# Wide cross-attention of a perceiver: TensorE's work regrouped into row, column and whole-array phases

## The chip, the cores and the metric

The kernel runs on one core of one Trainium2 chip. The metric is the device time of one execution in microseconds. The engines named below are TensorE (PE; its weight loads are listed apart as PEld), VectorE (DVE), ScalarE (ACT), GpSimd (POOL) and SyncE (SP, which here only issues DMAs). PE multiplies a stationary operand of up to 128x128, loaded first, with a moving operand of up to 512 columns. An operand pair that spans only 64 rows (a "row tile") or only 64 output columns (a "column tile") leaves half the array to another one.

## What is computed

The program is a two-layer perceiver: cross-attention, self-attention and experts, twice. The change lies in the first cross-attention alone, here called the wide attention: 4 batches, 256 queries, 4096 context rows, 16 heads of 64.

```python
q = (xn @ w_q).reshape(B, SQ, NUM_HEADS, DIM_HEAD)
k, v = jnp.split(context @ w_kv, 2, axis=-1)
scores = jnp.einsum('bqhd,bkhd->bhqk', q * SCALE, k)
attn = jax.nn.softmax(scores, axis=-1)
out = jnp.einsum('bhqk,bkhd->bqhd', attn, v).reshape(B, SQ, INNER)
```

All of it has float32 accuracy. The context, the key weights, the keys and the queries are each held as two float32r parts, a high one and the low rest, and a product of two such pairs is three matmuls (high x high, high x low, low x high). float32r matmuls take one pass; the weighing of the values is in plain float32, for which the profile counts two matmul records to an instruction.

## The kernel before

`wide_attention` (from L223) works through G = 32 groups, one per batch and pair of heads (PAIRS = 8). A group has CH = 32 chunks of 128 context rows, or CG = 8 blocks of 512. One loop index t counts pairs of chunks: ST = 16 steps to a group, a = t // ST and st = t % ST, 512 steps in all. Each engine has the same loop with its own order written out by hand, and semaphores join them.

Two steps of the PE loop, t odd and t even, issue:

- `weigh` twice (L505 on): probabilities x values of four chunks, in column tiles, the two heads beside each other (L511);
- `maximum` (L489): 128 queries x 512 keys of both heads in two row tiles, high parts alone, into the two-bank tile `ps_m`; DVE reduces it (L678) to the row maxima that the next group will subtract;
- `scores` (L531, L535): `ql` x high keys in row tiles, two heads at once, then a whole-array matmul that does the other two products at once. For this the tile `keys[i][h]` holds one head's high keys in its own 64 rows and the low keys in the other 64 rows, and `qh` is stored twice. They accumulate on a bank of `ps_s` into which ACT has first copied the negative maximum (L606, `initial`); ACT then takes the exponent (L614, `exponents`) into the ring `probs` of R = 8 chunks. There are BANKS = 3 such banks;
- `project_keys` (L450) on odd t: a 512-row block of keys for the next group, 6 whole-array matmuls of 512 columns into `ps_k`. ACT copies the high part (L589), DVE subtracts for the low part (L667), each once per head;
- a second `maximum` and `scores`, and `project_values` (L476) on even t: 12 whole-array matmuls of 256 columns into the bank `ps_v`, copied by DVE (L674). One run of 16 such units serves two groups; the list V_STEPS spreads it over 28 steps, so that one double step in eight has none and some have more.

Once a group PE adds `turn_maximum` (L499, whole array) and `denominator` (L518, column tiles). POOL adds the probabilities up into `acc` (L750, L753), 31 additions to a group. DVE divides (`copy_out`, `divide`: L694, L698, L702).

The context must also be split into its parts. A batch has 8 blocks and there are 32 in all. A block is fetched into `land` (L351), ACT makes the high part (L580, `split`), DVE the low part (L649, `split_low`) and SP stores it to `ctx_split` (L357), from which the key and value projections read it again (L367 and after). The first 8 blocks are split in a preamble before the loop, in which PE also projects the first group's keys and values. The other 24 are split one per group, for a = 0 to 23: in the loop before, ACT does it at the end of st == 4, and DVE at the end of st == 5, after that step's other work.

Of the kernel before, what the change touches and what calls it, by code (L numbers as in the profile page):

```python
# [24 lines left out]
P = 128  # L25
B = 4
SQ = 256
# [195 lines left out]
def wide_attention(nc, ctxT, w_kv, q_high, q_low, ctx_split, w_split, o_out, ident, ones):  # L223
# [10 lines left out]
    ST = CH // 2  # L234
    LAST = ST * G
    BANKS = 3
    SUMS = CH - 1
    BLOCKS = B * CG
    with nc.cleanup_on_exit(), ExitStack() as stack:
# [7 lines left out]
        keys = [[s.sb(f"keys{i}{h}", [P, SK], F32R) for h in range(2)] for i in range(2)]  # L247
        values = s.sb("values", [P, CH, 2 * P])
        probs = s.sb("probs", [P, R, 2 * SQ])
        acc = s.sb("acc", [P, 2 * SQ])  # L250
        w_stage = [probs[:, 2 * i:2 * i + 2, :].rearrange("p a (k j n) -> p a k j n", k=KD, j=2).bitcast(F32R) for i in range(2)]
        w_land = [probs[:, 4 + i, :].rearrange("p (k j n) -> p k j n", k=KD, j=2) for i in range(2)]
        qh = [s.sb(f"qh{i}", [P, 2, SQ], F32R) for i in range(3)]
# [8 lines left out]
        v_land = acc[:, :].rearrange("p (k n) -> p k n", k=KD)  # L262
# [4 lines left out]
        ps_v = s.ps("ps_v", [P, 512])  # L267
# [22 lines left out]
        V_STEPS = [20 + 2 * n for n in range(12)] + [43, 44, 45, 46]  # L290

        def key_block(t):

            n = CG + (t + 3) // 2
            return n if t % 2 and n < G * CG else None

        def max_unit(t):

            n = t + 1
            return (1 + n // ST, n % ST // 2, n % 2) if 1 + n // ST < G else None  # L300

        def value_unit(t):

            for q in (t // 32, t // 32 + 1):
                if 1 <= q < QUADS and t - 32 * (q - 1) in V_STEPS:
                    return q, V_STEPS.index(t - 32 * (q - 1))
            return None
# [6 lines left out]
        def _(sp):  # L314
# [22 lines left out]
            def queries(g):  # L337
                if g >= 3:
                    sp.wait_ge(s_ready, (g - 2) * CH)
                rows, cols = slice(g % PAIRS * P, (g % PAIRS + 1) * P), slice(g // PAIRS * SQ, (g // PAIRS + 1) * SQ)  # L340
                for half in range(2):
                    sp.dma_start(qh[g % 3][half * DH:(half + 1) * DH, :, :].bitcast(F32),
                                 q_high[rows, cols].rearrange("(h d) n -> d h n", h=2)).then_inc(q_in[g % 3], 16)
                sp.dma_start(ql[g % 3][:, :].bitcast(F32), q_low[rows, cols]).then_inc(q_in[g % 3], 16)

            def fetch(n):
                if n >= 2:
                    sp.wait_ge(low_ready, n - 1)
                if n == 2:
                    sp.wait_ge(opened, 1)  # L350
# [48 lines left out]
            for t in range(-2, LAST):  # L399
                a, st = t // ST, t % ST  # L400
                kb = key_block(t - 1)
                if kb is not None and kb + 2 < G * CG:
                    key_context(kb + 2)
                unit = value_unit(t - 1)
                if unit is not None and unit[1] % 2 and CG * unit[0] + unit[1] // 2 + 2 < QUADS * CG:
                    value_context(CG * unit[0] + unit[1] // 2 + 2)
                if t in (4, 8):
                    value_context(CG + t // 4 - 1)
                if t >= 0 and st == 1 and 3 <= a + 2 < G:
                    queries(a + 2)  # L410
                if t >= 0 and st == 6 and a < BLOCKS - CG:
                    store(a + CG)
                if t >= 0 and st == 7 and a + CG + 2 < BLOCKS:
                    fetch(a + CG + 2)
                if t >= 0 and st == 8 and a:
                    leave(a - 1)
                if t >= 0 and st == 12 and a + 3 < G:
                    key_weights(a + 3)
                if t >= 32 and t % 32 == 15 and t // 32 + 1 < QUADS:
                    value_weights(t // 32 + 1)  # L420
# [4 lines left out]
        def _(pe):  # L425
            def open_banks():
                pe.wait_ge(land_in[0], 16)
                for i in range(BANKS):
                    ins = pe.matmul(ps_s[i][:, :], ident[:, :], land[0][:, 0, :], start=True, stop=True)
                ins.then_inc(opened, 1)  # L430

            def project_keys(kb):
# [12 lines left out]
                if kb:  # L445
                    pe.wait_ge(kl_ready, 2 * kb)
# [8 lines left out]
            def project_values(q, hb, turns):  # L455
                vb = CG * q + hb // 2
                if q == 0:
                    source = stage[vb % 2]
                    pe.wait_ge(high_ready, vb + 1)
                    pe.wait_ge(low_ready, vb + 1)  # L460
                    if hb == 0:
                        pe.wait_ge(first_ready, 2)
                else:
# [4 lines left out]
                    pe.wait_ge(wide_ready, turns)  # L468
                if q or hb:
                    pe.wait_ge(v_ready, 2 * CG * q + hb)  # L470
                for i in range(2):
                    cols = slice((hb % 2 * 2 + i) * P, (hb % 2 * 2 + i + 1) * P)
                    n = 0
                    for c in range(KD):
                        for part, of in ((0, 0), (1, 0), (0, 1)):
                            ins = pe.matmul(ps_v[:, i * 256:(i + 1) * 256], source[:, of, c, cols], w_v[:, part, c, :],  # L476
# [4 lines left out]
            def maximum(g, k, half):  # L481
                if k == 0 and half == 0:
                    pe.wait_ge(q_in[g % 3], 48 * (g // 3 + 1))
                pe.wait_ge(kh_ready, (g * CG + k + 1) * 2)
                if g or k or half:
                    pe.wait_ge(m_taken, (g * CG + k) * 2 + half)
                for h in range(2):
                    r = slice(h * DH, (h + 1) * DH)
                    ins = pe.matmul(ps_m[:, h, :], qh[g % 3][r, h, half * P:(half + 1) * P],  # L489
                                    keys[g % 2][h][r, k * 512:(k + 1) * 512], start=True, stop=True)  # L490
                ins.then_inc(m_done, 1)

            def turn_maximum(g):
                pe.wait_ge(neg_ready, g + 1)
                pe.wait_ge(v_ready, 2 * CG + sum(value_unit(t) is not None for t in range(ST * g - 1)))
                for h in range(2):
                    for half in range(2):
                        col = h * SQ + half * P
                        ins = pe.matmul(ps_v[:, col:col + P], m_neg[:, 2 * half + h, :], ident[:, :], start=True, stop=True)  # L499
                ins.then_inc(mT_done, 1)  # L500

            def weigh(u):
                a, hb = u // ST, u % ST
                pe.wait_ge(exp_done, 2 * u + 2)
                pe.wait_ge(v_ready, 2 * CG * (a // 2) + hb + 1)  # L505
                if hb == 0 and a:
                    pe.wait_ge(o_copied, a)
                for c in (2 * hb, 2 * hb + 1):
# [6 lines left out]
            def denominator(a):  # L515
                pe.wait_ge(summed, (a + 1) * SUMS)
                for h in range(2):
                    ins = pe.matmul(ps_o[h * DH:(h + 1) * DH, SQ:2 * SQ], ones[:, 0:DH], acc[:, h * SQ:(h + 1) * SQ],  # L518
# [3 lines left out]
            def scores(t):  # L522
                a, c = t // ST, t % ST * 2
                n = 2 * t
                if c == 0:
                    pe.wait_ge(kl_ready, 2 * CG * (a + 1))
                pe.wait_ge(init_done, n + 2)
                for i in range(2):
                    for h in range(2):
                        r = slice(h * DH, (h + 1) * DH)  # L530
                        pe.matmul(ps_s[(n + h) % BANKS][:, i * SQ:(i + 1) * SQ], keys[a % 2][h][r, (c + i) * P:(c + i + 1) * P],  # L531
                                  ql[a % 3][r, :], start=False, stop=False, skip_group_check=True)
                for h in range(2):
                    for i in range(2):
                        ins = pe.matmul(ps_s[(n + h) % BANKS][:, i * SQ:(i + 1) * SQ], keys[a % 2][h][:, (c + i) * P:(c + i + 1) * P],  # L535
                                        qh[a % 3][:, h, :], start=False, stop=True, skip_group_check=True)
                    ins.then_inc(s_ready, 1)

            open_banks()
            for k in range(CG):  # L540
                project_keys(k)
                project_values(0, 2 * k, 0)
                if k:
                    maximum(0, k - 1, 0)
                project_values(0, 2 * k + 1, 0)
# [4 lines left out]
            for t in range(-3, LAST + 2):  # L550
                a, st = t // ST, t % ST
                if t % 2 and t >= 3:
                    weigh(t - 3)
                    weigh(t - 2)
                if st == 1 and t > 1:
                    denominator(a - 1)
                unit = max_unit(t)
                if t >= -1 and unit is not None:
                    maximum(*unit)
# [2240 lines left out]
```

## Time and profile before

| | us |
|---|---|
| device time, median of 3 runs | 4213.23 (4200.05 to 4216.68) |
| span of the profiled execution | 4206.0 |
| busy in it: PE / DVE / ACT / POOL | 3714.7 / 2654.0 / 2456.7 / 1649.3 |
| weighing of the wide attention, first to last start | 159.3 to 2077.6 |

A row of a timeline view has a start in us from the span's first instruction, a length in us, the engine, the line of the kernel, the operation, what it writes <- what it reads, the shape, and how many instructions were merged into the row. What stands in brackets is the time for which the engine had been idle before it, and what released it. The length of a PE row runs to the end of its last result, which lies in the time of what follows; the time that a group of matmuls takes from the engine is the distance between its start and the next group's start.

### The profile page before, as it was taken

How to read it: one execution, taken by the hardware profiler on the slowest of the kernel's cores; microseconds unless marked ns; L12 is line 12 of the kernel's file. 1: busy time of each engine (PE TensorE's matmuls, PEld its weight loads, DVE VectorE, ACT ScalarE, POOL GpSimd, SP SyncE). 2: the span in 40 equal slices, each digit the busy share in tenths (PEclk: the TensorE clock that was granted, in tenths of full speed). 3: DMA queues.
4: the chain of work that ended last, by engine and by line, in shares of the span. 5: the costliest groups of instructions: out<-in, count | busy, mean ns of one | idle time of the engine just before them, and what ended most of it. 6: DMA issues, size and time to landing. Idle time of an engine off the chain costs nothing. (4 is left out here: it accounts for less than half of the span.)

```text
span 4206.0 us, 77561 instructions
## 1 busy us (share of the span) xinstructions
PE 3714.7 (88%) x28216; PEld 2624.0 (62%) x28216; DVE 2654.0 (63%) x3564; ACT 2456.7 (58%) x4550; POOL 1649.3 (39%) x1365
## 2 busy tenths in 40 slices
PE   5899999999999999999777895699999987767399
PEld 3677777777777777777454794555555543334298
DVE  4666666666666666666145412477878877467577
ACT  3677777776777777677424111266666666435165
POOL 2566666666666666666502201201111000014033
PEclk9999999999999999999788897799999999879599
DMA  6777677777767766665110384788887844100011
GB/s 217 269 253 248 239 260 257 254 249 257 249 243 256 257 245 224 230 223 211 63 36 6 138 319 168 236 165 179 178 166 178 160 77 65 25 11 1 17 46 44
DMA packets 236312, 727.25 MB, mean 173 GB/s; under 512 B 47884, under 2 KB 133132, under 8 KB 167052
## 3 DMA queue, kind: packets, MB, share of 16 engines
q1 hardware_dynamic: 233248, 713.89, 54.9%
q0 software_dynamic: 2688, 8.39, 0.5%
q8 instruction: 230, 3.77, 0.4%
q14 instruction: 146, 1.20, 0.1%
HBM read 627.80 MB, written 94.37 MB: 172 GB/s over the span
## 5 line engine op out<-in xcount | busy, mean ns | idle before, releaser
L753 POOL TENSOR_TENSOR wa_acc<-wa_acc,wa_probs 128x512 f32<-128x512 f32 x960 | 1246.7, 1299 | 527.8 <-ACT wa_probs L614 447.9
L678 DVE TENSOR_REDUCE wa_mx<-wa_ps_m 128x2 f32<-128x1024 f32 x512 | 626.8, 1224 | 487.2 <-PE wa_ps_m L489 487.1
L614 ACT ACTIVATE wa_probs<-wa_ps_s 128x512 f32<-128x512 f32 x1024 | 556.1, 595 | 530.9 <-PE wa_ps_s L535 525.6
L1292 DVE TENSOR_REDUCE na_mx<-na_ps_m 128x2 f32<-128x1024 f32 x512 | 613.8, 1220 | 196.1 <-PE na_ps_m L1113 192.6
L1237 ACT ACTIVATE na_probs<-na_ps_s 128x512 f32<-128x512 f32 x1024 | 555.8, 595 | 309.9 <-PE na_ps_s L1133 307.6
L606 ACT ACTIVATE wa_ps_s<-wa_m_wide 128x512 f32<-128x512 f32 x1024 | 575.5, 605 | 1.0
L511 PE MATMUL wa_ps_o<-wa_probs,wa_values 128*64 128x256 f32 x4096 | 507.6, 391 | 0.0
L450 PE MATMUL wa_ps_k<-wa_k_ctx,wa_w_k 128*128 128x512 f32 x1488 | 388.8, 397 | 0.0
L476 PE MATMUL wa_ps_v<-wa_w_v,wa_v_ctx 128*128 128x256 f32 x2880 | 383.1, 283 | 0.0
L535 PE MATMUL wa_ps_s<-wa_qh,wa_keys 128*128 128x256 f32 x2048 | 382.2, 309 | 0.0
L511 PEld LDWEIGHTS wa_ps_o<-wa_probs,wa_values 128*64 128x64 f32 x4096 | 275.3, 138 | 149.5 <-issue 7.5
L476 PEld LDWEIGHTS wa_ps_v<-wa_w_v,wa_v_ctx 128*128 128x128 f32 x2880 | 364.0, 192 | 2.4
L667 DVE TENSOR_TENSOR wa_keys<-wa_ps_k,wa_keys 64x512 fp32r<-64x512 f32 x512 | 352.3, 688 | 18.5 <-ACT wa_keys L589 2.5
L1133 PEld LDWEIGHTS na_ps_s<-na_q,na_keys 52*128 52x128 f32 x2048 | 160.2, 189 | 282.2 <-ACT na_probs L1237 258.3
L1133 PE MATMUL na_ps_s<-na_q,na_keys 52*128 52x256 f32 x2048 | 259.8, 333 | 86.2 <-ACT na_probs L1237 81.9
L535 PEld LDWEIGHTS wa_ps_s<-wa_qh,wa_keys 128*128 128x128 f32 x2048 | 276.2, 190 | 70.2 <-issue 0.6
L589 ACT ACTIVATE wa_keys<-wa_ps_k 64x512 fp32r<-64x512 f32 x512 | 300.4, 587 | 26.7 <-PE wa_ps_k L450 20.5
L1363 POOL TENSOR_TENSOR na_k_masked<-na_k_masked,na_k_high 128x512 fp32r<-128x512 f32 x64 | 83.4, 1306 | 592.4 <-ACT na_k_high L1219 592.1
L450 PEld LDWEIGHTS wa_ps_k<-wa_k_ctx,wa_w_k 128*128 128x128 f32 x1488 | 263.7, 189 | 43.6 <-issue 0.4
L1147 PE MATMUL na_ps_o<-na_probs,na_v_all 128*17 128x256 f32 x4096 | 277.9, 390 | 0.0
L489 PE MATMUL wa_ps_m<-wa_keys,wa_qh 64*128 64x512 f32 x1024 | 258.3, 501 | 4.9 <-DVE wa_mx L678 3.5
L674 DVE COPY wa_values<-wa_ps_v 128x512 f32<-128x512 f32 x256 | 177.0, 692 | 88.6 <-PE wa_ps_v L476 81.6
(341 smaller groups left out, 5382.4 us busy)
## 6 DMA issues: line engine op xcount, KB each, us to landing
wa_k_ctx<-ctx_split SPq DMA_DIRECT2D x248, 1024.0 KB, 5.0
wa_v_ctx<-ctx_split SPq DMA_DIRECT2D x120, 1024.0 KB, 5.6
na_ctx<-ctx_split SPq DMA_DIRECT2D x56, 1024.0 KB, 11.8
na_keys<-k_rows SPq DMA_DIRECT2D x384, 128.0 KB
ctx_split<-wa_stage SPq DMA_DIRECT2D x32, 1024.0 KB, 9.7
wa_land<-in_ctxT SPq DMA_DIRECT2D x32, 512.0 KB, 10.0
ge_w_b<-in_w_rows SPq DMA_DIRECT2D x8, 2048.0 KB, 8.2
k_rows<-na_k_high SPq DMA_DIRECT2D x64, 256.0 KB, 3.3
```

The source lines that it names most:

```text
L450: ins = pe.matmul(ps_k[:, :], w_k[g % 2][:, part, c, :], source[:, of, c, :], start=(n == 0), stop=(n == 3 * KD - 1))
L476: ins = pe.matmul(ps_v[:, i * 256:(i + 1) * 256], source[:, of, c, cols], w_v[:, part, c, :], start=(n == 0), stop=(n == 3 * KD - 1))
L511: ins = pe.matmul(ps_o[h * DH:(h + 1) * DH, 0:SQ], values[:, c, col:col + DH], probs[:, c % R, h * SQ:(h + 1) * SQ], start=(c == 0), stop= ...
L535: ins = pe.matmul(ps_s[(n + h) % BANKS][:, i * SQ:(i + 1) * SQ], keys[a % 2][h][:, (c + i) * P:(c + i + 1) * P], qh[a % 3][:, h, :], start ...
L606: act.activation(ps_s[n % BANKS][:, :].rearrange("p (c n) -> p c n", c=2), of_head, ACT.Copy).then_inc(init_done, 1)
L614: act.activation(probs[:, c % R:c % R + 2, h * SQ:(h + 1) * SQ], ps_s[n % BANKS][:, :].rearrange("p (c n) -> p c n", c=2), ACT.Exp).then_i ...
L667: dve.tensor_tensor(keys[g % 2][h][lo, cols], ps_k[hi, :], keys[g % 2][h][hi, cols].bitcast(F32), ALU.subtract).then_inc(kl_ready, 1)
L678: dve.tensor_reduce(mx[:, half, :, k], ps_m[:, :, :], AX.X, ALU.max).then_inc(m_taken, 1)
L753: pool.tensor_tensor(acc[:, :], acc[:, :], probs[:, c % R, :], ALU.add).then_inc(summed, 1)
L1133: ins = pe.matmul(ps_s[h][:, i * SQ:(i + 1) * SQ], keys[a % 3][r, (2 * t + i) * P:(2 * t + i + 1) * P], q[a % 3][r, :], start=True, stop=True)
L1237: act.activation(probs[:, c % RP:c % RP + 2, h * SQ:(h + 1) * SQ], ps_s[h][:, :].rearrange("p (c n) -> p c n", c=2), ACT.Exp).then_inc(exp ...
L1292: dve.tensor_reduce(mx[:, half, :, k], ps_m[n % 2][:, :, :], AX.X, ALU.max).then_inc(m_taken, 1)
```

## The change

The wide attention's loops are rewritten; nothing else of the program is touched.

- The loop index is now j, of 4 chunks (SS = 8 iterations to a group). PE's order within one is: first `maximum`, eight chunk scores of two heads, second `maximum` (all row tiles); `weigh` of the four chunks before (column tiles), and `denominator`; then whole array: `turn_maximum`, `project_values`, and `project_keys` last.
- `scores` does all three products in row tiles, two heads at once. `keys_high` and `keys_low` are tiles of their own with both heads in 128 rows, so ACT and DVE each make a block of keys in one instruction where they used two, and `qh` is loaded once.
- PSUM: `ps_s` has 4 banks where it had 3; `ps_v` is gone. Values and the turned maximum are written to `ps_m`, so `project_values` waits until DVE has reduced both maxima of the iteration (`m_taken`), and the next iteration's `maximum` waits until DVE has copied the values (`v_ready`).
- `acc` is doubled, so POOL's first addition of a group waits for a denominator one group earlier.
- In the preamble the values go to the `ps_s` banks by turns, and `open_banks` moves behind it.
- The orders of ACT, DVE and SP are rewritten too. A block is split at st == 2 by both ACT and DVE.

```diff
-    ST = CH // 2
-    LAST = ST * G
-    BANKS = 3
+    SS = CH // 4
+    LAST = SS * G
+    BANKS = 4
...
+            def scores(t):
...
                 for i in range(2):
+                    cols = slice((c + i) * P, (c + i + 1) * P)
+                    for n, (of, q) in enumerate(((keys_low, qh), (keys_high, qh), (keys_high, ql))):
+                        for h in range(2):
+                            r = slice(h * DH, (h + 1) * DH)
+                            ins = pe.matmul(ps_s[(2 * t + h) % BANKS][:, i * SQ:(i + 1) * SQ], of[a % 2][r, cols], q[a % 3][r, :],
+                                            start=False, stop=(n == 2), skip_group_check=True)
...
+            for j in range(-3, LAST + 1):
+                a, st = j // SS, j % SS
+                of_max, kb, units = max_block(j), key_block(j), value_units(j)
+                if of_max is not None:
+                    pe.wait_ge(v_ready, values_before(j))
+                    if st == 0:
+                        pe.wait_ge(wide_ready, a + 1)
+                    maximum(*of_max, 0)
+                if 0 <= j < LAST:
+                    scores(2 * j)
+                    scores(2 * j + 1)
+                if of_max is not None:
+                    maximum(*of_max, 1)
+                if j >= 1:
+                    weigh(j - 1)
+                if st == 0 and j > 0:
                     denominator(a - 1)
+                if st == SS - 1 and a + 1 < G:
+                    pe.wait_ge(m_taken, maxima_through(j))
                     turn_maximum(a + 1)
+                for n, (q, hb) in enumerate(units):
+                    pe.wait_ge(m_taken, maxima_through(j))
+                    pe.wait_ge(v_ready, values_before(j))
+                    if n and st == SS - 1 and a + 1 < G:
+                        pe.wait_ge(wide_ready, a + 2)
+                    project_values(q, hb, ps_m[:, n, :])
                 if kb is not None:
                     project_keys(kb)
...
         @block.scalar
...
+            for j in range(-3, LAST):
+                a, st = j // SS, j % SS
+                turning = st == SS - 1 and a + 1 < G
+                kb = key_block(j)
+                if j >= 0:
+                    for n in range(4):
+                        exponents(4 * j + n)
+                if turning:
+                    take_maximum(a + 1)
+                if j >= -1:
+                    for n in range(4):
+                        initial(4 * j + 4 + n)
                 if kb is not None:
                     take_keys(kb)
+                if j >= 0 and st == 2 and a < BLOCKS - CG:
                     split(a + CG)
...
         @block.vector
...
+            for j in range(-3, LAST + 2):
+                a, st = j // SS, j % SS
+                of_max, kb = max_block(j), key_block(j - 1)
+                if st == SS - 1 and a + 1 < G:
+                    finish_maximum(a + 1)
+                if st == 1 and j > 1:
+                    copy_out(a - 1)
+                if of_max is not None:
+                    take_maximum(*of_max, 0)
                 if kb is not None:
                     take_keys(kb)
+                if of_max is not None:
+                    take_maximum(*of_max, 1)
+                if st == 1 and j > 1:
                     divide(a - 1)
+                if j >= 0 and st == 2 and a < BLOCKS - CG:
                     split_low(a + CG)
+                for n, (q, hb) in enumerate(value_units(j)):
+                    take_values(q, hb, ps_m[:, n, :])
```

`split_low` waits for `high_ready`, which ACT's `split` of the same block raises. `value_units(j)` gives one unit in 12 of 16 iterations, two in 2 and none in 2; `key_block(j)` is a block for every j below 245.

## Rows read from the trace of the kernel before

**Rows 1.** Page: PE's part; then the matmuls of L511, first and last start.
```profile
PE 3714.7 (88%) x28216; PEld 2624.0 (62%) x28216; DVE 2654.0 (63%) x3564; ACT 2456.7 (58%) x4550; POOL 1649.3 (39%) x1365
...
L511 PE MATMUL wa_ps_o<-wa_probs,wa_values x4096: 378/380/691, 159.3 to 2077.6; 128*64 128x256 f32 x196
```
**Rows 2.** Busy time by stretch: us, then busy (instructions) by engine, PEclk, DMA share, GB/s.
```profile
200.00:2000.00 1800.00, 1796.67 (x13161) 1353.59 (x13161) 1201.72 (x1358) 1299.50 (x2431) 1195.59 (x921) 1.00 0.69 244
```
**Rows 3.** Timeline of PE, one double step: start, length, line, tiles, count.
```profile
1003.76 1.60 PE L476 MATMUL wa_ps_v<-wa_w_v,wa_v_ctx 128*128 128x256 f32 x12
1005.29 1.95 PE L511 MATMUL wa_ps_o<-wa_probs,wa_values 128*64 128x256 f32 x16
1007.17 0.51 PE L489 MATMUL wa_ps_m<-wa_keys,wa_qh 64*128 64x512 f32 x2
1007.51 0.40 PE L531 MATMUL wa_ps_s<-wa_ql,wa_keys 64*128 64x256 f32 x4
1007.84 0.74 PE L535 MATMUL wa_ps_s<-wa_qh,wa_keys 128*128 128x256 f32 x4
1008.42 1.55 PE L450 MATMUL wa_ps_k<-wa_k_ctx,wa_w_k 128*128 128x512 f32 x6
1009.90 0.50 PE L489 MATMUL wa_ps_m<-wa_keys,wa_qh 64*128 64x512 f32 x2
...
1011.15 0.28 PE L476 MATMUL wa_ps_v<-wa_w_v,wa_v_ctx 128*128 128x256 f32 x1
```
**Rows 4.** The same in narrow windows: each row starts at a group's second instruction or pair.
```profile
1003.88 0.40 PE L476 MATMUL wa_ps_v<-wa_w_v,wa_v_ctx 128*128 128x256 f32 x2
...
1007.63 0.28 PE L531 MATMUL wa_ps_s<-wa_ql,wa_keys 64*128 64x256 f32 x2
...
1008.07 0.41 PE L535 MATMUL wa_ps_s<-wa_qh,wa_keys 128*128 128x256 f32 x2
...
1008.65 0.40 PE L450 MATMUL wa_ps_k<-wa_k_ctx,wa_w_k 128*128 128x512 f32 x1
```
**Rows 5.** Timeline of the preamble's end, where one maximum follows another with nothing between.
```profile
137.79 0.49 PE L489 MATMUL wa_ps_m<-wa_keys,wa_qh 64*128 64x512 f32 x2 [1.59 <-DVE wa_mx L678]
138.32 1.23 DVE L678 TENSOR_REDUCE wa_mx<-wa_ps_m 128x2 f32<-128x1024 f32 x1 [0.68 <-PE wa_ps_m L489]
139.69 0.79 PE L489 MATMUL wa_ps_m<-wa_keys,wa_qh 64*128 64x512 f32 x2 [1.41 <-DVE wa_mx L678]
```
**Rows 6.** Timeline: keys to ACT, then a block's two splits, and a values copy.
```profile
122.42 1.67 PE L450 MATMUL wa_ps_k<-wa_stage,wa_w_k 128*128 128x512 f32 x6
124.13 1.21 ACT L589 ACTIVATE wa_keys<-wa_ps_k 64x512 fp32r<-64x512 f32 x2 [0.89 <-PE wa_ps_k L450]
...
94.31 1.06 ACT L580 ACTIVATE wa_stage<-wa_land 128x1024 fp32r<-128x1024 f32 x1 [4.63 <-DMA ctx_split<-wa_stage]
95.40 1.22 DVE L649 TENSOR_TENSOR wa_stage<-wa_land,wa_stage 128x1024 fp32r<-128x1024 f32 x1 [0.36 <-ACT wa_stage L580]
...
1559.52 0.69 DVE L674 COPY wa_values<-wa_ps_v 128x512 f32<-128x512 f32 x1
```
**Rows 7.** PE after an idle stretch: timeline, then that stretch in the view by windows.
```profile
83.86 2.90 PE L476 MATMUL wa_ps_v<-wa_w_v,wa_stage 128*128 128x256 f32 x12 [2.81 <-DVE wa_values L674]
86.56 1.86 PE L450 MATMUL wa_ps_k<-wa_stage,wa_w_k 128*128 128x512 f32 x6
...
120.40 1.67 PE L476 MATMUL wa_ps_v<-wa_w_v,wa_stage 128*128 128x256 f32 x12 [1.54 <-DVE wa_values L674]
...
83.90:87.10 3.20, 3.20 (x14) 3.10 (x15) 0.30 (x1) 0.21 (x1) 2.68 (x4) 0.50 1.01 354
```
**Rows 8.** Timeline of the last group: POOL, PE's waits for ACT, and the last denominator.
```profile
2028.24 5.51 POOL L753 TENSOR_TENSOR wa_acc<-wa_acc,wa_probs 128x512 f32<-128x512 f32 x4 [0.60 <-ACT wa_probs L614]
2028.71 0.50 PE L531 MATMUL wa_ps_s<-wa_ql,wa_keys 64*128 64x256 f32 x4 [1.44 <-ACT wa_ps_s L606]
...
2035.90 0.39 PE L531 MATMUL wa_ps_s<-wa_ql,wa_keys 64*128 64x256 f32 x2 [1.43 <-ACT wa_ps_s L606]
...
2079.61 0.65 PE L518 MATMUL wa_ps_o<-wa_acc,g_ones 128*64 128x256 f32 x4 [1.67 <-POOL wa_acc L753]
```

More of the change, by code:

```diff
@@ L288, in wide_attention, with key_block, max_block, maxima_through @@
         block = stack.enter_context(nc.Block())
[L290 to L307, printed above, removed]
+        def key_block(j):
+            n = CG + j + 3
+            return n if CG <= n < G * CG else None
+        def max_block(j):
+            n = j + 1
+            return (1 + n // SS, n % SS) if 0 <= n < SS * (G - 1) else None
+        def maxima_through(j):
+            return 2 * (CG + min(max(j + 2, 0), SS * (G - 1)))
+        def value_units(j):
+            q, f = (j + 6) // (2 * SS), (j + 6) % (2 * SS)
+            if not 1 <= q < QUADS or f > 13:
+                return []
+            return [(q, hb) for hb in ((f,) if f < 12 else (2 * f - 12, 2 * f - 11))]
+        def values_before(j):
+            return 2 * CG + sum(len(value_units(i)) for i in range(-2, j))
         def sums_through(c):
@@ L488, in maximum @@
                     r = slice(h * DH, (h + 1) * DH)
-                    ins = pe.matmul(ps_m[:, h, :], qh[g % 3][r, h, half * P:(half + 1) * P],
-                                    keys[g % 2][h][r, k * 512:(k + 1) * 512], start=True, stop=True)
+                    ins = pe.matmul(ps_m[:, h, :], qh[g % 3][r, half * P:(half + 1) * P],
+                                    keys_high[g % 2][r, k * 512:(k + 1) * 512], start=True, stop=True)
                 ins.then_inc(m_done, 1)
@@ L498, in turn_maximum, with weigh @@
                         col = h * SQ + half * P
-                        ins = pe.matmul(ps_v[:, col:col + P], m_neg[:, 2 * half + h, :], ident[:, :], start=True, stop=True)
+                        ins = pe.matmul(ps_m[:, 1, col:col + P], m_neg[:, 2 * half + h, :], ident[:, :], start=True, stop=True)
                 ins.then_inc(mT_done, 1)
[L502 to L506, printed above, removed]
+            def weigh(j):
+                a, st = j // SS, j % SS
+                pe.wait_ge(exp_done, 4 * j + 4)
+                pe.wait_ge(v_ready, 2 * CG * (a // 2) + 2 * st + 2)
+                if st == 0 and a:
                     pe.wait_ge(o_copied, a)
-                for c in (2 * hb, 2 * hb + 1):
+                for c in range(4 * st, 4 * st + 4):
                     for h in range(2):
@@ L586, in take_keys @@
                     act.wait_ge(s_ready, (g - 2) * CH + 4 * k + 4)
-                for h in range(2):
-                    r = slice(h * DH, (h + 1) * DH)
-                    act.activation(keys[g % 2][h][r, k * 512:(k + 1) * 512], ps_k[r, :], ACT.Copy).then_inc(kh_ready, 1)
+                act.activation(keys_high[g % 2][:, k * 512:(k + 1) * 512], ps_k[:, :], ACT.Copy).then_inc(kh_ready, 1)
             def take_maximum(g):
```

176 lines of the change are left out of this document (57 added, 119 removed).

## The prediction

> **What bounds the kernel now.** First the page: PE is busy 88% of the span, and L511, which only the wide attention has, runs from 159.3 to 2077.6 us [rows 1]; the changed loops are under half of the 4206 us. Then the busy time by stretch: between 200 and 2000 us PE is busy 1796.7 of 1800 us at the full clock, ACT 1300, DVE 1202, POOL 1196 [rows 2]. So PE sets the time there, and a wait of another engine costs nothing until it reaches PE. Last the timeline of PE. One double step (from now on an iteration: 4 chunks) is 1003.76 to 1011.15, 7.39 us, and its groups take, start to start [rows 3]: values 1.53, weighing 1.88, maximum 0.34, `ql` scores 0.33, whole-array scores 0.58, keys 1.48, and again 0.34, 0.33 and 0.58 us. The last two repeat the rows shown.
>
> **What a change of phase costs.** Inside a group the second matmul follows the first after 0.12 us for 256 columns over the whole array, after 0.12 for a pair of 256-column row tiles (two instructions at once), after 0.23 for 512 columns [rows 3, 4]. Each group next to a change of form takes more. 12 x 0.12 = 1.44 for the values, but 1.53 until the weighing starts: 0.09 to drain. The maximum takes 0.34, not 0.23: its weights are loaded in the open, 0.11. Two `ql` pairs take 0.33, not 0.24: 0.09 of draining. The first whole-array scores matmul takes 0.23 (1007.84 to 1008.07) instead of 0.12: 0.11. The keys take 1.48 for 6 x 0.232: 0.09. So a change costs about 0.20 us, of which 0.09 drains and 0.11 loads (0.05 into column tiles, whose load is half as wide). Before, an iteration has five changes: values to weighing, weighing to row, row to whole, keys to row, row to whole.
>
> **Part 1, the regrouping.** After, there are three: row to column, column to whole, whole to row. The first two stand next to each other in no row read here; I price each half by the same halves above (bounds: 0 and 0.3 us). The columns streamed do not change: `scores` had two `ql` pairs and four whole-array matmuls twice, 12 slots of 0.118, and now has 12 row pairs. Whether 12 pairs in a row hold 0.12 is not shown, the longest run here being two; 0.13 would cost 0.1 us an iteration. Sum: maximum 0.34, scores 1.42, second maximum 0.23 + 0.09, weighing 1.88, values 0.11 + 1.44, keys 1.48 = 6.99 us, a gain of 0.40 us.
>
> **Part 2, the new wait between the two maxima.** Before, the two maxima of an iteration are 2.7 us apart. Now only 12 score pairs stand between them, and both write `ps_m`, so the second waits for DVE to reduce the first. The preamble's end shows that distance alone: 137.79, DVE starts at 138.32 for 1.23, next maximum at 139.69, that is 1.90 us [rows 5]. The scores fill 0.34 + 1.42 = 1.76. PE waits 0.14, and because it waits, the next load is in the open too (0.11): 0.25 us given back. Queued behind it is everything on PE. Bounds: 0 and 0.35. The iteration is 7.24, net gain 0.15. It holds for the 245 iterations with keys: **-36 us**. The wait of the values for the second maximum is covered: 1.9 us from its start for DVE, plus some 0.1 for the key subtraction ahead of it, against 0.34 + 1.88 of PE's work. The wait of the first maximum for the values' copy is covered by the keys, 1.48 us against about 0.3 + 0.69 + 0.14.
>
> **Part 3, the block splits at st == 2.** That last cover fails once a group. In DVE's order `split_low` now stands ahead of the iteration's `take_values`; it waits for ACT's `split`, which stands behind ACT's `take_keys(kb)` of the same iteration; and those keys are the last thing that PE does in it. PE's next iteration begins with a wait for the values. So PE finishes the keys and then watches a chain: key results out at 1.55 us after the keys' start [rows 3], ACT 0.04 later, 0.6 for the key copy, 1.06 for the split, 0.03 to DVE, 1.22 for the low part, 0.69 for the values' copy, 0.14 to PE [rows 5, 6]. That is 5.3 us, less some 0.1 by which instructions of one engine overlap. Without it the maximum would start at 1.48. **PE stands for 3.8 us.** Before, ACT's and DVE's halves were a step apart, and nothing that PE needed at once stood behind them. It happens for a = 1 to 23 (for a = 0 there are no values yet; there only the second maximum is late, about 2.4 us): 23 x 3.8 + 2.4 = **+90 us**. Bounds of one: 3.5 and 4.1. SP is held by this too: `store` stands first in its st == 3 and waits for the low part, and the next key block's fetch stands behind it, but that block is needed only at the end of the next iteration.
>
> **Part 4, the clock after such a stop.** After 2.81 us of idling in the preamble the view by windows shows 0.50, the lower level (1.2 GHz), and 12 value matmuls and 6 key matmuls take 2.90 and 1.86 us [rows 7] where 1.67 and 1.67 are normal [rows 6, 7]: 1.4 us lost. After 1.54 us there is no loss [rows 7]. The new stop is longer than the first, so I take 1.3 us, a little less since the first maxima wait for DVE anyway: 23 x 1.3 = **+30 us**, bounds 0 and 60. The Trainium skill (TensorE: Matmul & The Clock Gate, "Why this matters for your kernels") says the same from its own measurements, that waits between bursts of matmuls send the clock back to the lower rate; it gives this change a cost that a count of instructions and stops would miss, +30 in my sum, or 0 if its rule did not hold.
>
> **Part 5, what is spared elsewhere.** ACT and DVE each save one instruction of 0.6 to 0.7 us an iteration, SP one DMA a group, POOL a wait: nothing while PE is the bound. In the last group there are no values, keys or maxima, and PE waits 1.43 us for ACT in every iteration of about 7.2 us (2028.71 to 2035.90) [rows 8]. With all four exponents ahead of all four initial copies PE no longer waits twice; then POOL is the bound, 4 additions in 5.51 us [rows 8], so 8 x 1.4 us could go, less at the start and end of the group: **-10 us** (0 to -14). POOL's second accumulator hides its old wait. The preamble has the values copied behind PE's back (waits of 1.5 us twice a block), but its splits also wait for stores [rows 6], and the loop's start is longer by one key block and two maxima waits of 1.9 us [rows 5]: 0, between -6 and +8. Turns and denominators cost the same.
>
> **The sum** against the profiled span: 4206 - 36 + 90 + 30 - 10 = 4280. The span lies 7 us under the median of the runs, so **4287 us**.
>
> **Rivals.**
> - *The clock holds.* Everything as above without part 4: 4257. For it: the last stretch before the stop is dense work, and whether the clock falls may depend on where the stop lies. Against: rows 7. Chance 0.16.
> - *The split chain does not reach PE, and the kernel is faster.* One mechanism: the stop at st == 2. If from the keys' start to the values' copy it takes under 1.48 + (36 + 10) / 23 = 3.5 us instead of 5.3, the change gains; with none it is 4213 - 46 = 4167. For it: each link is short and each engine has idle time. Against: the links are in series by program order, and every one has a row. Chance 0.12.
> - *The row pairs do not keep their pace, or another engine's new order reaches PE.* ACT now does 4 exponents and 4 initial copies in one run, 4.4 us of 7.2; if in a long row phase a pair took 0.14 us, or one more wait of 0.25 us an iteration appeared, that is 60 us on top: 4347. Against: nothing in the two-pair runs hints at it. Chance 0.10.
> - The forecast has the rest, 0.62.
>
> **From these the numbers.** The range goes from 4225, below the clock rival with a smaller stop, to 4340, which takes in the upper bound of the clock's cost and of part 2; about 2 in 10 lie outside. Half a per cent (21 us) is about what a measurement of this kernel can tell from no change. Faster than 4192: the split rival, 0.12. Within 4192 to 4234: the low ends of the clock rival and of parts 1 and 2 together, 0.07. Slower: 0.81.
>
> **What the profile after would show.** L489 in pairs 1.90 us apart in every iteration, with an idle time released by L678; PE's groups otherwise at the same distances, the iteration 7.24 us. Once a group for a = 1 to 23, PE idle for 3.8 us before L489, released by L674, with L580 and L649 in that gap, and a window at the lower clock behind it. Between 1600 us and the last group, where no blocks are left to split, groups are shorter than before by about 1.2 us. The prediction is wrong if ACT splits a block before the keys of that iteration are projected, or if the gap is there and PE's other work has become much shorter than 6.99 us.

## The result

| | kernel before | changed kernel |
|---|---|---|
| device time, median | 4206.64 us (4 runs beside it) | 4269.89 us (4266.9 to 4274.87, 4 runs) |
| ratio, 95% interval | | 1.0151 (1.013 to 1.0172) |
| span of the profiled execution | 4206.0 us | 4266.0 us |

The change makes the kernel 63 us slower; forecast were +74 on the profiled span, and 4287 us. The page of the changed kernel, its parts 1 and 5, has PE 33 us less busy in a span 60 us longer, and a wait that was not there:

```profile
PE 3682.1 (86%) x30262; PEld 2604.0 (61%) x30262; DVE 2495.9 (59%) x3308; ACT 2310.7 (54%) x4294; POOL 1639.3 (38%) x1365
...
L488 PE MATMUL wa_ps_m<-wa_keys_high,wa_qh 64*128 64x512 f32 x1024 | 260.1, 497 | 107.4 <-DVE wa_values L673 83.7
```

L488 is the maximum's matmul (L489 before). PE stood idle in front of it for 107 us, 84 of them until DVE had copied the values.

**An ordinary iteration**, timeline of the changed kernel (the row pairs of L530 between the two maxima left out). Its counterpart is [rows 3]:

```profile
1815.84 0.50 PE L488 MATMUL wa_ps_m<-wa_keys_high,wa_qh 64*128 64x512 f32 x2 [0.18 <-DVE wa_values L673]
...
1816.38 1.23 DVE L677 TENSOR_REDUCE wa_mx<-wa_ps_m 128x2 f32<-128x1024 f32 x1 [0.60 <-PE wa_ps_m L488]
...
1817.76 0.49 PE L488 MATMUL wa_ps_m<-wa_keys_high,wa_qh 64*128 64x512 f32 x2
1818.18 1.95 PE L509 MATMUL wa_ps_o<-wa_probs,wa_values 128*64 128x256 f32 x16
...
1820.06 1.69 PE L475 MATMUL wa_ps_m<-wa_w_v,wa_v_ctx 128*128 128x256 f32 x12
1821.58 1.55 PE L452 MATMUL wa_ps_k<-wa_k_ctx,wa_w_k 128*128 128x512 f32 x6
...
1823.06 0.50 PE L488 MATMUL wa_ps_m<-wa_keys_high,wa_qh 64*128 64x512 f32 x2
```

The first maximum of this iteration starts at 1815.84, so it takes 7.22 us where it took 7.39. The second maximum starts 1.92 us after the first, 0.15 us after DVE's reduction ended (1816.38 + 1.23 = 1817.61): the wait of part 2.

**The iteration after a block split**, the same view:

```profile
994.32 1.55 PE L452 MATMUL wa_ps_k<-wa_k_ctx,wa_w_k 128*128 128x512 f32 x6
995.90 0.60 ACT L591 ACTIVATE wa_keys_high<-wa_ps_k 128x512 fp32r<-128x512 f32 x1 [2.39 <-PE wa_ps_k L452]
996.39 1.05 ACT L584 ACTIVATE wa_stage<-wa_land 128x1024 fp32r<-128x1024 f32 x1
997.48 1.23 DVE L650 TENSOR_TENSOR wa_stage<-wa_land,wa_stage 128x1024 fp32r<-128x1024 f32 x1 [5.23 <-ACT wa_stage L584]
998.62 0.68 DVE L673 COPY wa_values<-wa_ps_m 128x512 f32<-128x512 f32 x1
...
999.36 0.50 PE L488 MATMUL wa_ps_m<-wa_keys_high,wa_qh 64*128 64x512 f32 x2 [3.49 <-DVE wa_values L673]
...
1002.16 2.80 PE L509 MATMUL wa_ps_o<-wa_probs,wa_values 128*64 128x256 f32 x16
```

Read it as a staircase: down to the maximum at 999.36, each row starts within 0.11 us of the end of the one above. The values lay ready in PSUM, but DVE copied them only at 998.62, since it was waiting for the ACT split (idle 5.23 us). The next maximum comes 5.04 us after the keys' start, not 1.48: PE lost 3.56 us. Then the weighing takes 2.80 instead of 1.95 us, because the clock had fallen, as the view by windows shows for the stretch behind the stop (us, busy by engine with counts, PEclk, DMA share, GB/s):

```profile
1000.50:1003.90 3.40, 3.40 (x24) 2.22 (x22) 2.45 (x3) 3.16 (x7) 1.99 (x2) 0.50 1.02 325
```

0.50 is the lower level, 1.2 GHz. The clock did not fall in the stop itself: from 994.00 to 999.30 the same view reads 1.00, and the row pairs of L530 still follow each other after 0.12 us until 1000.5, 1.1 us after PE had resumed.

### The profile page after: what moved, and what is told of

It is laid out like the page before. It is cut to its first block and busy times, and to the rows that moved or that the text cites. A ratio compares the mean times of both kernels' runs of the same rounds, so it can differ in the third digit from the quotient of the medians.

```text
span 4266.0 us, 80912 instructions
## 1 busy us (share of the span) xinstructions
PE 3682.1 (86%) x30262; PEld 2604.0 (61%) x30262; DVE 2495.9 (59%) x3308; ACT 2310.7 (54%) x4294; POOL 1639.3 (38%) x1365
## 5 line engine op out<-in xcount | busy, mean ns | idle before, releaser
L616 ACT ACTIVATE wa_probs<-wa_ps_s 128x512 f32<-128x512 f32 x1024 | 531.1, 602 | 215.0 <-PE wa_ps_s L530 210.8
L608 ACT ACTIVATE wa_ps_s<-wa_m_wide 128x512 f32<-128x512 f32 x1024 | 557.3, 619 | 1.0
L673 DVE COPY wa_values<-wa_ps_m 128x512 f32<-128x512 f32 x240 | 165.6, 690 | 458.4 <-PE wa_ps_m L475 458.4
L591 ACT ACTIVATE wa_keys_high<-wa_ps_k 128x512 fp32r<-128x512 f32 x256 | 153.4, 599 | 476.2 <-PE wa_ps_k L452 475.8
L475 PE MATMUL wa_ps_m<-wa_w_v,wa_v_ctx 128*128 128x256 f32 x2880 | 398.1, 289 | 0.0
L475 PEld LDWEIGHTS wa_ps_m<-wa_w_v,wa_v_ctx 128*128 128x128 f32 x2880 | 355.5, 190 | 69.2 <-issue 69.2
L488 PE MATMUL wa_ps_m<-wa_keys_high,wa_qh 64*128 64x512 f32 x1024 | 260.1, 497 | 107.4 <-DVE wa_values L673 83.7
L530 PE MATMUL wa_ps_s<-wa_qh,wa_keys_low 64*128 64x256 f32 x2048 | 298.9, 287 | 5.9 <-ACT wa_ps_s L608 5.1
L530 PE MATMUL wa_ps_s<-wa_ql,wa_keys_high 64*128 64x256 f32 x2048 | 298.0, 286 | 0.0
L530 PE MATMUL wa_ps_s<-wa_qh,wa_keys_high 64*128 64x256 f32 x2048 | 297.8, 286 | 0.0
```

Of the source, the lines that this page charges most:

```text
L475: ins = pe.matmul(bank[:, i * 256:(i + 1) * 256], source[:, of, c, cols], w_v[:, part, c, :], start=(n == 0), stop=(n == 3 * KD - 1))
L530: ins = pe.matmul(ps_s[(2 * t + h) % BANKS][:, i * SQ:(i + 1) * SQ], of[a % 2][r, cols], q[a % 3][r, :], start=False, stop=(n == 2), skip_ ...
L608: act.activation(ps_s[n % BANKS][:, :].rearrange("p (c n) -> p c n", c=2), of_head, ACT.Copy).then_inc(init_done, 1)
L616: act.activation(probs[:, c % R:c % R + 2, h * SQ:(h + 1) * SQ], ps_s[n % BANKS][:, :].rearrange("p (c n) -> p c n", c=2), ACT.Exp).then_i ...
```

## The experiments

Each experiment takes out or enlarges one term of the prediction. Where a text speaks of "the loop", it is the time from PE's first score to the last group's denominator in the profiled run: 1929.8 us before and 1992.4 in the changed kernel. Unless said otherwise its edit is made to the changed kernel, and times are compared with its 4270 us.

### Is it the order of the split on ACT?

```diff
+                if j >= 0 and st == 2 and a < BLOCKS - CG:
+                    split(a + CG)
                 if kb is not None:
                     take_keys(kb)
-                if j >= 0 and st == 2 and a < BLOCKS - CG:
-                    split(a + CG)
```

> The changed kernel with one edit: in ACT's order the split of a block stands ahead of take_keys in its iteration (st == 2), no longer behind it. If the stops at st == 2 are the chain keys, key copy, split, low part, values' copy, they go: ACT is idle before the keys arrive, so the low part is ready before the values are. 24 groups lose about 4.6 us each (3.6 of stop and 1.0 of lower clock), so about 4270 - 110 = 4160 us, faster than the kernel before (4207) by 1.1%. If the time comes from the new distance of the maxima or from slower row tiles instead, the kernel stays at 4250 to 4270. If the stop is held by something else of the split (its stores, its fetch), the gap before the first maximum stays.

Measured: 4185.87 us, ratio to the kernel before 0.9952 (0.9936 to 0.9967). Two lines in another order are worth 84 us, and the change is now faster than the kernel before. But 26 us are missing against the forecast of this run. Its timeline at a split, in an odd group:

```profile
944.11 1.07 ACT L584 ACTIVATE wa_stage<-wa_land 128x1024 fp32r<-128x1024 f32 x1
945.00 1.55 PE L452 MATMUL wa_ps_k<-wa_k_ctx,wa_w_k 128*128 128x512 f32 x6
945.21 1.28 DVE L650 TENSOR_TENSOR wa_stage<-wa_land,wa_stage 128x1024 fp32r<-128x1024 f32 x1 [2.29 <-ACT wa_stage L584]
946.41 0.68 DVE L673 COPY wa_values<-wa_ps_m 128x512 f32<-128x512 f32 x1
...
947.15 0.50 PE L488 MATMUL wa_ps_m<-wa_keys_high,wa_qh 64*128 64x512 f32 x2 [0.59 <-DVE wa_values L673]
```

ACT was not idle before the keys, as I had written: its run of four exponents and four initial copies ends only at 944.1, 0.9 us ahead of the keys' start. The low part then still stands before the values' copy, and the maximum comes 2.15 us after the keys' start instead of 1.48. The iterations with a split take 8.30 us where 7.23 is normal. In the 12 odd groups the multiply's 0.40 (below) is part of that, and it is in the changed kernel too: an odd group with a split is 0.65 us longer than one without, each of the 11 even ones 1.06. That makes some 20 us for what is left of the chain. In the loop the edit brings 91 us (1992.4 to 1901.2) of the 110 forecast, so 19 are missing there, about these. The other 7 lie outside the loop, in the part of the program that no edit touches: after the last denominator the profiled runs take between 2122 and 2131 us.

### Is it the place of the values' copy on DVE?

```diff
+                for n, (q, hb) in enumerate(value_units(j)):
+                    take_values(q, hb, ps_m[:, n, :])
                 if j >= 0 and st == 2 and a < BLOCKS - CG:
                     split_low(a + CG)
-                for n, (q, hb) in enumerate(value_units(j)):
-                    take_values(q, hb, ps_m[:, n, :])
```

> The changed kernel with one edit: in DVE's order the values' copy stands ahead of split_low at st == 2; ACT's order is as changed. The copy then reaches PE in time and the first maximum starts at once, but DVE takes split_low before it reduces that maximum. By the chain from the start of the keys: split_low ends at 4.4 us, the reduction at 5.6, the second maximum starts at 5.7 where 3.4 is normal: a stop of 2.3 us between the maxima instead of 3.6 ahead of the first. So 24 x 1.3 us less, and somewhat less loss by the clock since the scores lie in between: 4225 us, between 4215 and 4245. If only the values' copy matters, it falls to 4160 like the kernel with the split ahead; if the copy's place does not matter, it stays at 4270.

Measured: 4227.45 us, ratio to before 1.0055 (1.0033 to 1.0077). The point forecast was 4225. The stop moves from before the first maximum to between the two and shrinks by the expected amount: in 16 of the 23 groups from a = 1 on, the iteration with the stop takes 9.5 us where 7.23 is normal, 2.3 more. In the other seven it takes 11.1, since there the clock fell behind the same stop. The timeline of one group of each kind, and the view by windows of the second:

```profile
1037.09 0.50 PE L488 MATMUL wa_ps_m<-wa_keys_high,wa_qh 64*128 64x512 f32 x2 [2.26 <-DVE wa_mx L677]
...
1098.96 0.50 PE L488 MATMUL wa_ps_m<-wa_keys_high,wa_qh 64*128 64x512 f32 x2 [2.27 <-DVE wa_mx L677]
1099.39 2.94 PE L509 MATMUL wa_ps_o<-wa_probs,wa_values 128*64 128x256 f32 x16
...
1100.20:1103.60 3.40, 3.40 (x18) 2.11 (x15) 0.52 (x1) 0.21 (x1) 2.56 (x3) 0.50 0.48 145
```

Both ends of the chain are thereby placed: ACT's split behind the key copy makes it long, DVE's order decides who is hit.

### Is the slower work after the stop the clock, and is the clock's fall PE's idling?

```diff
                 if kb is not None:
                     project_keys(kb)
+                if kb is not None and st == 2 and 1 <= a < BLOCKS - CG:
+                    for _ in range(12):
+                        pe.matmul(ps_m[:, 1, :], w_v[:, 0, 0, 0:P], w_v[:, 0, :, :], start=True, stop=True)
```

> The changed kernel with 12 idle matmuls of 512 columns (12 x 0.232 = 2.8 us) after the keys at st == 2, for a = 1 to 23, on a PSUM bank that nobody reads. They lie in the stop of 3.6 us and add no time of their own; what remains of idling is 0.8 us. If the clock's fall is a cost of the stop, it disappears: the granted clock in the 200 to 1600 us stretch goes from 0.98 to 1.00 and the time falls by 23 x 1.0 = 23 us to about 4247. If the slower iteration after the stop is caused by something else than PE's idling, the time stays at 4270 or rises a little.

Measured: 4244.51 us, ratio to before 1.0092 (1.0072 to 1.0112). More matmuls, 25 us less time. The timeline shows them in the stop, and what is left of it:

```profile
981.93 2.88 PE L576 MATMUL wa_ps_m<-wa_w_v 128*128 128x512 f32 x12
...
985.59 0.49 PE L488 MATMUL wa_ps_m<-wa_keys_high,wa_qh 64*128 64x512 f32 x2 [0.78 <-DVE wa_values L676]
...
987.94 1.95 PE L509 MATMUL wa_ps_o<-wa_probs,wa_values 128*64 128x256 f32 x16
```

The maximum is still 5.04 us after the keys (980.55), and the weighing behind it takes 1.95 us, not 2.80. In the view by windows from 200 to 1600 us the clock reads 1.00, and 0.98 without the filler. 25 us over 23 stops are 1.1 us each, or 1.3 over the 19 behind which the clock had fallen (below): a cost of the stop that a count of waiting time does not contain.

### What does the wait between the maxima cost?

The kernel with the split ahead, in which DVE reduces half of each maximum's columns:

```diff
-                dve.tensor_reduce(mx[:, half, :, k], ps_m[:, :, :], AX.X, ALU.max).then_inc(m_taken, 1)
+                dve.tensor_reduce(mx[:, half, :, k], ps_m[:, :, 0:256], AX.X, ALU.max).then_inc(m_taken, 1)
```

> The kernel with the split ahead, in which DVE reduces only the first 256 of each 512 columns of a maximum, so the row maxima are taken over half of the keys (part of the computation left out). The reduction takes about 0.6 us instead of 1.23, and the second maximum no longer waits. If the wait between the maxima costs 0.25 us an iteration as priced, the time falls by 245 x 0.25 = 61 us against the kernel with the split ahead, to about 4100, and the iteration is 6.99 us. If the wait is hidden by something that comes just behind it, the fall is under 20 us.

Measured: 4113.48 us, ratio to before 0.9783 (0.9763 to 0.9802), 72 us less than with the split ahead alone. PE's timeline:

```profile
1003.93 0.50 PE L488 MATMUL wa_ps_m<-wa_keys_high,wa_qh 64*128 64x512 f32 x2
...
1005.70 0.39 PE L488 MATMUL wa_ps_m<-wa_keys_high,wa_qh 64*128 64x512 f32 x2
1006.02 1.95 PE L509 MATMUL wa_ps_o<-wa_probs,wa_values 128*64 128x256 f32 x16
```

The two maxima are 1.77 us apart (forecast without the wait: 1.76) instead of 1.92, and the second now runs 0.39 us, not 0.50: its weights were loaded under the last score pair (PE's weight load starts at 1005.58, the matmul at 1005.70). From the first maximum to the weighing it is 2.09 us instead of 2.34. The gain is 0.25 us an iteration as priced, and the ordinary iteration takes 6.97 us; forecast for the change without the wait were 6.99. 245 x 0.25 = 61; the loop gains 65 (1901.2 to 1836.4), since in groups without a split the shorter reduction also helps at st == 1 and 2 (7.49 to 6.97, 7.63 to 6.97). The other 7 us of the 72 lie outside the loop and were not taken apart.

### The orders put right

ACT and DVE as in the first two experiments together, and the multiply of the division moved two iterations on:

```diff
                 if st == 1 and j > 1:
                     divide(a - 1)
+                if j > 1 and (st == 3 and a >= 1 or j == LAST + 1):
+                    multiply(a - 1)
```

> The changed kernel with both edits of order (ACT splits ahead of take_keys, DVE copies the values ahead of split_low) and a third: the division's multiply (L700), which takes 1.40 us in the changed kernel and 0.49 in the one before, moves from st == 1 to st == 3, behind the second maximum. With the split ahead alone, the st == 2 iterations still took 8.30 us instead of 7.23 (about 23 times 1.07 us), since the low part stood ahead of the values' copy; and st == 1 or 2 takes 0.26 to 0.40 us too much in every group, which I put down to the multiply (32 x 0.33 = 10 us). Expected: every iteration with one value unit 7.23 us, 4186 - 25 - 10 = 4151 us, 1.3% faster than the kernel before. If the extra 1.07 us is not DVE's order, 4176; if the multiply is innocent, 4161.

Measured: 4152.05 us, ratio to before 0.9875 (0.9859 to 0.9892); the forecast was 4151. That it came out within 1 us is luck, as the next run shows. PE hardly waits any more. This is the view of its waits from 200 to 2000 us (waited for: us in total, times, longest).

```profile
PE wa_ps_m L488 <- DVE wa_mx L677: 5.7, 15, 0.4
PE wa_ps_s L530 <- ACT wa_ps_s L608: 2.2, 5, 1.0
PE wa_ps_m L488 <- DVE wa_values L673: 0.8, 1, 0.8
```

The same with the multiply back at st == 1:

> The kernel with all three order edits, without the third: the multiply of the division is back at st == 1. Theory: at that place it runs beside POOL's additions and takes 1.40 us instead of 0.45, which makes DVE late for the next maximum or the values' copy by 0.26 to 0.40 us once a group: 4152 + 10 = 4162, with the st == 1 iterations of even groups at 7.49 us and the st == 2 iterations of odd groups at 7.6. Rival: the delay was part of the split chain, and the time stays at 4152.

Measured: 4169.41 us, ratio to before 0.9909 (0.9888 to 0.9931). The multiply's place is worth 17 us (19 in the loop, 1891.6 to 1872.2), more than the 10 forecast; the values' copy, the other edit that this kernel has and the one with the split ahead has not, brings 16.5 (10 in the loop) and not 25. Two sizes were wrong and their sum was right. The st == 1 iterations of even groups are back at 7.48, the st == 2 ones of odd groups at 7.62, and, which I had not foreseen, the st == 3 ones of odd groups at 8.04 as long as there are blocks to split: there DVE is late already and has `split_low` to do as well. So the new place of the values' copy gains only in even groups (63.36 to 62.32 us) as long as the multiply stands at st == 1; the odd ones even lose (57.75 to 57.92).

### What does a change of form cost?

The kernel with all orders right, with the weighing cut in two around the values. The work is the same; there are two more changes of form in 165 iterations:

```diff
+                cut = bool(units) and j >= 1 and st not in (0, SS - 1)
                 if j >= 1:
-                    weigh(j - 1)
+                    weigh(j - 1, 0 if cut else None)
...
                     project_values(q, hb, ps_m[:, n, :])
+                if cut:
+                    weigh(j - 1, 1)
                 if kb is not None:
                     project_keys(kb)
```

First two chunks and two:

> The kernel with all three order edits, in which PE cuts the weighing in two where there are values and st is not 0 or 7 (165 iterations): two chunks, the values, the other two chunks, the keys. The work is the same, the changes of form are five instead of three. If each costs what the trace before showed (0.09 to drain and 0.05 for the load into column tiles; 0.10 to drain and 0.11 for the load into the whole array), the two cost 0.35 us and those iterations take 7.58: 165 x 0.35 = +58 us against the uncut kernel. If a change costs only its draining, +0.19 and 31 us; if a change is nearly free and the gain came from elsewhere, under 10 us.

Measured: 4268.39 us, ratio to before 1.0149 (1.0131 to 1.0168): +116 us, twice the forecast. The edit did more than it was meant to. The view of PE's waits, 200 to 2000 us:

```profile
PE wa_ps_m L475 <- DVE wa_mx L681: 47.5, 156, 0.3
```

The values wait for the second maximum's reduction. In the uncut order 1.9 us of weighing cover it; half the weighing does not. These waits are 47.5 of the 116 us, so this run does not give the price of a change. Cut into three chunks and one, the cover stays:

> As the kernel with two more changes, but the weighing is cut into three chunks and one, so that 1.3 us of it still lie between the second maximum and the values. The cut into two and two had left the values waiting 0.30 us for DVE in 156 iterations (47.5 us), which is not the price of a change. Here the second maximum's reduction is done 1.91 us after its start, and PE comes to the values 0.43 + 0.05 + 1.30 + 0.10 = 1.88 us after it, so at most 0.05 + 0.1 us of wait. If a change costs what the rows showed, the cut iterations take 7.58 us (7.23 + 0.35) and the time is the uncut kernel's 4152 + 58 = 4210, up to 4225 with the remaining wait. If the changes are nearly free, 4152 to 4165.

Measured: 4205.32 us, ratio to before 0.9998 (0.9986 to 1.001), 53 us more than uncut (50 in the loop), forecast +58; st == 7 of the odd groups, which is not cut itself, becomes shorter (8.51 to 8.12). PE waits for nothing in that stretch. An iteration of it:

```profile
1008.68 1.51 PE L509 MATMUL wa_ps_o<-wa_probs,wa_values 128*64 128x256 f32 x12
1010.13 1.69 PE L475 MATMUL wa_ps_m<-wa_w_v,wa_v_ctx 128*128 128x256 f32 x12
1011.74 0.65 PE L509 MATMUL wa_ps_o<-wa_probs,wa_values 128*64 128x256 f32 x4
1012.33 1.65 PE L452 MATMUL wa_ps_k<-wa_k_ctx,wa_w_k 128*128 128x512 f32 x6
1013.91 0.50 PE L488 MATMUL wa_ps_m<-wa_keys_high,wa_qh 64*128 64x512 f32 x2
```

The weighing takes 1.45 + 0.59 = 2.04 instead of 1.88 us, the values 1.61 instead of about 1.53, the keys 1.58 instead of 1.48: 0.34 us for two changes, iterations of 7.57 to 7.59. The cut iteration has five changes of form as the iteration before had, and the wait between the maxima on top: 7.58 - 0.25 = 7.33 us without it, against 7.39. So most of what the regrouping brings, 0.34 of 0.42 us, is the two changes that it saves. That the whole kernel takes the same time as the kernel before is chance: from group 1 to group 29 the loop is 11 us slower, and the shorter first and last two groups make up for it.

## Why the prediction was right, term by term

The mechanisms of parts 1 to 4 are found in the trace, and each has a run that takes it out or adds to it; part 5 is read from the trace alone. The sum came within 17 us of the measured time partly because errors of single terms cancel: the stops and the end of the loop went better than forecast, and DVE's multiply was not in the sum.

**Part 1 held.** 0.40 us an iteration without the wait: 6.97 us with half reductions against 7.39 before is 0.42. The prices of changes that no row before showed side by side were the sum of their halves: row to column 0.09 in the kernel with half reductions (the second maximum takes 0.32 until the weighing, not 0.23), and in the cut kernel 0.34 for whole to column and column to whole together. The row pairs kept 0.12 us over twelve pairs: 1.76 us of maximum and scores were forecast, 1.77 measured.

**Part 2 held.** 1.92 us between the maxima where 1.90 was read from the preamble, an iteration of 7.22 us for 7.24. Over 245 iterations the net gain was (7.39 - 7.23) x 245 = 39 us, forecast 36. In the six groups 24 to 29, which split nothing, 1.0 us a group is gained on average where 1.2 was forecast; 1.3 it is in even groups and 0.7 in odd ones, and the multiply's 0.26 and 0.40 are the difference.

**Part 3 held, somewhat oversized.** 3.56 us of stop for 3.8: I gave the overlap of neighbouring instructions of one engine 0.1 us in all, but it is nearly that at each step (the split starts at 996.39, 0.11 before the key copy's end, the copy of the values 0.09 before the low part's end).

**Part 4 held.** 1.3 us a stop were forecast; filling the stop saves 1.1 on average, 1.3 where the clock fell.

The groups' lengths give stop and clock together: with a split 67.1 us (even groups) and 62.0 (odd), without one, from group 24 on, 62.3 and 57.1, so 4.8 us. In four of the 23 groups (2, 8, 15 and 23) it is only 3.5, and the next iteration has its normal 7.22 us: there the clock held. In all 19 x 4.8 + 4 x 3.5 = 105 us; forecast were 118. What decides whether the clock falls is open: it held behind four of the 23 stops of 3.5 us, and in the kernel with the values' copy moved it fell behind seven of 23 stops of 2.3 us. The claim that for a = 0 only 2.4 us are lost was low: 4.4 (10.25 against the 5.81 of an iteration without values), 2.8 of them the wait between the maxima and the rest the clock, which fell there too.

**Part 5 held in kind.** The last group ends on POOL, whose additions stand without a gap, and PE waits for it at the end:

```profile
2101.46 42.41 POOL L751 TENSOR_TENSOR wa_acc<-wa_acc,wa_probs 128x512 f32<-128x512 f32 x30
...
2143.92 1.12 PE L516 MATMUL wa_ps_o<-wa_acc,g_ones 128*64 128x256 f32 x4 [7.51 <-POOL wa_acc L751]
```

From the group's first scores to its denominator it is 46.1 us (2097.8 to 2143.9) where it was 58.6 (2021.0 to 2079.6), a gain of 12.5; forecast 10. The group before it, where maxima and keys run out, gains 3 us more than its share (57.9 us against 62.0). The loop started 1.8 us later; forecast 0.

**What was missed.** DVE's multiply at st == 1, priced at nothing as "turns and denominators cost the same": 0.26 or 0.40 us in every group, some 10 us. The smaller stops and the larger gain at the end (13 and 5 us) more than make up for it. From the first scores to the last denominator it is 1929.8 us before and 1992.4 after, +62.5; the terms as measured are -39 + 105 + 4.4 + 10 - 12.5 - 3 = +65. The 2.5 us between were not taken apart. The span grew by 60.0: the loop's 62.5, the start's 1.8, and 4.3 less behind the last denominator, where the change does nothing.

**The rivals.** "The clock holds" (4257) falls with the filled stop, though in four groups of 23 it did hold. "The split chain does not reach PE" falls with the staircase above; but its threshold was right in kind: with the split ahead the copy's end lies 2.1 us after the keys' start, under the 3.5 us named, and the kernel is faster than before. "The row pairs do not keep their pace" falls with the iteration of 7.22 us. The saving that the change is about, 39 us, is real, and a side effect of its rewritten orders, 105 us, is nearly three times as large.

## What to carry to other kernels

When work is regrouped on the engine that sets the time, walk every other engine's order at the same step: the harm here came from one copy that stood behind an instruction that waited for the last thing PE does. A cover is a number: the values' copy had 1.48 us of keys, the second maximum 1.76 us of scores against 1.92 needed, and where it was too short the wait came out at full size. A change between row tiles, column tiles and the whole array cost about 0.17 us on PE (0.34 for two); it pays to save one only if what stood between two dependent steps is still long enough.

## What the hardware showed that I had not expected

DVE's multiply of two SBUF tiles (L700) takes 1.40 us on average in the changed kernel, where the same instruction took 0.49 before and 0.45 when moved. The changed kernel's timeline shows it beside POOL's additions, which also read SBUF:

```profile
1755.08 1.28 POOL L751 TENSOR_TENSOR wa_acc<-wa_acc,wa_probs 128x512 f32<-128x512 f32 x1
...
1755.19 1.46 DVE L700 TENSOR_TENSOR wa_o_sb<-wa_o_raw,wa_rden 128x256 f32<-128x256 f32 x1
```

It starts 0.11 us after an addition, and ends 0.29 us after that addition's end. In the version with the multiply moved it takes 0.42 us though POOL is as busy, because it starts 0.10 us before the end of an addition:

```profile
1580.99 1.28 POOL L755 TENSOR_TENSOR wa_acc<-wa_acc,wa_probs 128x512 f32<-128x512 f32 x1 [1.67 <-ACT wa_probs L616]
...
1582.17 0.42 DVE L702 TENSOR_TENSOR wa_o_sb<-wa_o_raw,wa_rden 128x256 f32<-128x256 f32 x1
```

The rows between the two extremes agree. In the kernel before, one multiply starts when 0.78 us of an addition are left (it starts at 2028.24 [rows 8] and ends at 2029.51) and takes 1.06; in the kernel with half reductions one starts with 0.53 left and takes 0.81:

```profile
2028.73 1.06 DVE L702 TENSOR_TENSOR wa_o_sb<-wa_o_raw,wa_rden 128x256 f32<-128x256 f32 x1
...
555.09 0.81 DVE L700 TENSOR_TENSOR wa_o_sb<-wa_o_raw,wa_rden 128x256 f32<-128x256 f32 x1
```

In every trace, whenever more than 0.15 us of an addition are left, the multiply's length is that rest and 0.28 to 0.29 us; alone it takes 0.42. So an engine can be held by another with which it exchanges nothing, and this shows in the profile as a longer instruction, not as idle time. The Trainium skill (SBUF — State Buffer, "Who interferes with whom") states that a DVE instruction with two SBUF inputs contends with a GpSimd instruction that reads SBUF, and that the sharing is an exclusive lock. The rows agree as far as the multiply waits for the addition; whether an addition waits for a multiply they do not show, and that it is the shared port and nothing else was not tested here.
